# Mixture of experts: lists three ahead, first scatter as a plain store, dense additions before the sparse experts, first batch loaded at half of the last scatters

### What does this kernel compute?

```python
scores = softmax(xt @ Wr, axis=-1)                 # N = 4096 rows, 8 experts
G, idx = top_k(scores.T, 1024)                     # per expert
X_in = xt[idx]
h = gelu(einsum('ekd,edh->ekh', X_in, W1) + b1)
X_e = einsum('ekh,ehd->ekd', h, W2) + b2
out = zeros((N, D)).at[idx.reshape(-1)].add(G[..., None] * X_e)
x = x + gb * out                                   # end of block 0
h = layernorm(x) * (1 + ca) + sa                   # start of block 1
```

### Which lines change?

Lists are made three experts ahead instead of two: the third one-hot is formed before the loop, the third list after the first four matmuls of the first sparse expert. The first sparse expert's scatter stores instead of adding. The additions of the three dense chunks to X stand before the sparse experts and no longer before the last dense chunk. The last expert's scatters count on two semaphores, and the first batch is loaded when the first four of them have landed, the second when all have. The addition of the last dense chunk stands before the first batch's rows. The root of batch 0 is formed on VectorE by a bit shift and three Newton steps, not on GpSimd.

```diff
--- before.py
+++ after.py
@@ -1182,6 +1182,7 @@
     IT_OF = [ITS.index(rx + 1) for rx in range(NR)]
     LOOP = 3
     AHEAD = 2
+    LISTS = 3
     GATE = 2 * NS
     ST = sb("ST", [P, 2 * P])
     SCh, upper, upm, group = g.SCh, g.upper, g.upm, g.group
@@ -1248,6 +1249,7 @@
     R_rdy, l_ps, l_free, idx_rdy = sem("m_onehot"), sem("m_list_ps"), sem("m_list_copied"), sem("m_idx")
     gat = [[sem(f"m_gathered{i}_{h}") for h in range(2)] for i in range(4)]
     scat = sem("m_scattered")
+    low_ranks = sem("m_low_ranks_scattered")
     x_ps, x_cp, h_ps, h_cp, o_ps, o_cp, oT_ps, y_rdy = (sem("m_" + n) for n in
                                                         ("xT_ps", "xT_copied", "h_ps", "gelu", "out_ps", "out_copied",
                                                          "out_transposed", "y"))
@@ -1275,7 +1277,7 @@
             pool.wait_ge(idx_rdy, rx + 1)
             if rx >= 4:
                 pool.wait_ge(x_ps, 2 * (rx - 4) + 2)
-                pool.wait_ge(y_rdy, 2 * (rx - 4) + 2)
+                pool.wait_ge(y_rdy, 2 * LOOP + 2 * (rx - 4) + 2)
             for k in range(NS):
                 nc.gpsimd.indirect_dma_start(out=XG[rx % 4][:, k, :], out_offset=None, in_=g.d_tab,
                                              in_offset=bass.IndirectOffsetOnAxis(ap=idx[:, rx + 1, k:k + 1], axis=0)
@@ -1286,10 +1288,14 @@
                 pool.wait_ge(scat, 16 * NS * rx)
             for k in range(NS):
                 if k % 4 == 0:
-                    pool.wait_ge(y_rdy, 2 * rx + k // 4 + 1)
-                nc.gpsimd.indirect_dma_start(out=g.d_acc, out_offset=bass.IndirectOffsetOnAxis(ap=idx[:, rx + 1, k:k + 1], axis=0),
-                                             in_=Y[rx % 2][:, k, :], in_offset=None,
-                                             compute_op=ALU.add).then_inc(scat, 16)
+                    pool.wait_ge(y_rdy, 2 * LOOP + 2 * rx + k // 4 + 1)
+                place = bass.IndirectOffsetOnAxis(ap=idx[:, rx + 1, k:k + 1], axis=0)
+                if rx == 0:
+                    put = nc.gpsimd.indirect_dma_start(out=g.d_acc, out_offset=place, in_=Y[0][:, k, :], in_offset=None)
+                else:
+                    put = nc.gpsimd.indirect_dma_start(out=g.d_acc, out_offset=place, in_=Y[rx % 2][:, k, :], in_offset=None,
+                                                       compute_op=ALU.add)
+                put.then_inc(low_ranks if rx == NR - 1 and k < NS // 2 else scat, 16)
 
         for rx in range(AHEAD):
             gathers(rx)
@@ -1297,9 +1303,9 @@
             if rx + AHEAD < NR:
                 gathers(rx + AHEAD)
             scatters(rx)
-        pool.wait_ge(scat, 16 * NS * NR)
+        pool.wait_ge(low_ranks, 16 * NS // 2)
+        pool.wait_ge(scat, 16 * NS * NR - 16 * NS // 2)
         pool.drain()
-        g.first_root(pool)
         pool.wait_ge(g.computed, 3)
 
     def vector_part(dve):
@@ -1397,6 +1403,7 @@
         for rx in range(AHEAD):
             onehot(rx)
             index(rx)
+        onehot(AHEAD)
         V.tensor_tensor(gate0[:, :], sel[:, 0, :], g.SC[:, 0, :], ALU.mult)
 
         qk4 = g.w_qkv[:, 0:2 * D].rearrange("c (h d) -> c h d", d=DH)
@@ -1405,39 +1412,40 @@
         V.tensor_scalar(g.m1[:, :], g.mu[:, :], -1.0, 1.0, ALU.mult, ALU.add)
         def dense_outputs(c):
             for h in range(2):
-                dve.wait_ge(oT_ps, 2 * NR + 2 * c + h + 1)
+                dve.wait_ge(oT_ps, 2 * (c + (NR if c == LOOP else 0)) + h + 1)
                 for i in range(4):
                     t = NS * c + 4 * h + i
                     last = V.scalar_tensor_tensor(g.X[:, t, :], ps_o[h][:, P * i:P * i + P], gate0[:, t:t + 1], g.X[:, t, :],
                                                   ALU.mult, ALU.add)
                 last.then_inc(y_rdy, 1)
 
+        for c in range(LOOP):
+            dense_outputs(c)
         for it in range(LOOP, len(ITS)):
             e, j = ITS[it], it - LOOP
             rx = e - 1
             if e:
-                if rx + AHEAD < NR:
-                    onehot(rx + AHEAD)
-                    index(rx + AHEAD)
+                if rx == 0:
+                    index(AHEAD)
+                if rx + LISTS < NR:
+                    onehot(rx + LISTS)
+                    index(rx + LISTS)
                 for h in range(2):
-                    dve.wait_ge(oT_ps, 2 * rx + h + 1)
+                    dve.wait_ge(oT_ps, 2 * LOOP + 2 * rx + h + 1)
                     if rx >= 2 and h == 0:
                         dve.wait_ge(scat, 16 * NS * (rx - 1))
                     dve.wait_ge(gat[rx % 4][h], 16 * 4 * (rx // 4 + 1))
                     V.tensor_tensor(Y[rx % 2][:, 4 * h:4 * h + 4, :], ps_o[h][:, :].rearrange("p (k d) -> p k d", d=D),
                                     bc(XG[rx % 4][:, 4 * h:4 * h + 4, D + e:D + e + 1], [P, 4, D]),
                                     ALU.mult).then_inc(y_rdy, 1)
-            else:
-                for c in range(LOOP):
-                    dense_outputs(c)
             dve.wait_ge(gg_ps, j + 1)
             gate = [ps_l[:, GATE + D * k:GATE + D * k + D] for k in range(3)]
             V.tensor_copy(g.GG[:, j, :], gate[0])
             V.tensor_tensor(g.WPG[:, j, :], gate[1], g.w_proj[:, :], ALU.mult)
             V.tensor_tensor(g.BPG[:, j, :], gate[1], g.b_proj[:, :], ALU.mult)
             V.scalar_tensor_tensor(g.WVG[:, j, :], gate[2], 0.5, g.WT[:, 2, :], ALU.mult, ALU.mult).then_inc(gg_cp, 1)
+        dense_outputs(LOOP)
         g.first_rows(dve)
-        dense_outputs(LOOP)
         dve.drain().then_inc(g.computed, 1)
         dve.wait_ge(g.computed, 3)
 
@@ -1455,8 +1463,8 @@
                 pe.wait_ge(l_free, rx)
             if rx >= AHEAD:
                 pe.wait_ge(wT_cp, 1)
-            if rx > AHEAD:
-                pe.wait_ge(gg_cp, rx - AHEAD)
+            if rx > LISTS:
+                pe.wait_ge(gg_cp, rx - LISTS)
             for t in range(NTILE):
                 last = T_.matmul(ps_l[:, 0:2 * NS], R[rx % 2][:, t, :], A[:, rx + 1, t, :], start=(t == 0), stop=(t == NTILE - 1))
             last.then_inc(l_ps, 1)
@@ -1485,12 +1493,10 @@
         def second(it, h, c):
             if c == 0:
                 pe.wait_ge(h_cp, NC_DI * (2 * it + h + 1))
-                if it == len(ITS) - 1:
-                    pe.wait_ge(y_rdy, 2 * (NR + LOOP - 1) + h + 1)
-                elif it >= 1 and ITS[it - 1] == 0:
+                if it >= LOOP:
+                    pe.wait_ge(y_rdy, 2 * (it - 1) + h + 1)
+                elif it >= 1:
                     pe.wait_ge(o_cp, 2 * it - 1 + h)
-                elif it >= 1:
-                    pe.wait_ge(y_rdy, 2 * (ITS[it - 1] - 1) + h + 1)
             last = T_.matmul(ps_o[h][:, :], g.w2[:, ITS[it], c, :], H[h][:, c, :], start=(c == 0), stop=(c == NC_DI - 1))
             if c == NC_DI - 1:
                 last.then_inc(o_ps, 1)
@@ -1502,8 +1508,10 @@
             last.then_inc(oT_ps, 1)
 
         def dense_outputs_T(c, h):
-            if c < LOOP:
-                pe.wait_ge(y_rdy, 2 * (NR - 1 + c) + h + 1)
+            if c == 0:
+                pe.wait_ge(o_cp, 2 * (LOOP - 1) + h + 1)
+            elif c < LOOP:
+                pe.wait_ge(y_rdy, 2 * (c - 1) + h + 1)
             else:
                 pe.wait_ge(o_cp, 2 * len(ITS) - 1 + h)
             for k in range(4):
@@ -1524,7 +1532,7 @@
             last.then_inc(wT_ps, 1)
 
         def gates(b):
-            pe.wait_ge(l_free, min(b + AHEAD + 1, NR))
+            pe.wait_ge(l_free, min(b + LISTS + 1, NR))
             if b >= 1:
                 pe.wait_ge(gg_cp, b)
             for k, (l, c) in enumerate(((0, 5), (1, 2), (1, 5))):
@@ -1565,6 +1573,9 @@
         for k in range(42, 48):
             dense(k)
         mix_weights_T()
+        for c in range(LOOP):
+            for h in range(2):
+                dense_outputs_T(c, h)
         for h in range(2):
             rows_T(0, h)
         for it in range(LOOP, len(ITS)):
@@ -1574,8 +1585,10 @@
                     if ITS[it - 1] and e and h == 0 and c == 2:
                         outputs_T(it - 1, 1)
                     first(it, h, c)
-            if e and e - 1 + AHEAD < NR:
-                lists(e - 1 + AHEAD)
+                if e == 1 and h == 0:
+                    lists(AHEAD)
+            if e and e - 1 + LISTS < NR:
+                lists(e - 1 + LISTS)
             if it + 1 < len(ITS) and ITS[it + 1]:
                 for h in range(2):
                     rows_T(e, h)
@@ -1587,9 +1600,6 @@
                 outputs_T(it, 0)
             if e == NR:
                 outputs_T(it, 1)
-                for c in range(LOOP):
-                    for h in range(2):
-                        dense_outputs_T(c, h)
         for h in range(2):
             dense_outputs_T(LOOP, h)
         pe.drain().then_inc(g.computed, 1)
@@ -1619,7 +1629,7 @@
             act.wait_ge(o_ps, 2 * it + h + 1)
             if e:
                 if e >= 2:
```

(34 more changed lines are left out.)

### What does the profiler show before the change?

The page is one execution under the profiler, slowest core; times in us unless marked ns, Lnnn a source line. Parts: engine busy times, 40 slices in busy tenths (PEclk is TensorE's granted clock), DMA queues, the critical chain, the costliest instruction groups (busy, mean ns, idle before and its releaser), DMA issues.

```text
span 955.3 us, 16301 instructions
## 1 busy us (share of the span) xinstructions
PE 799.2 (84%) x5862; PEld 388.3 (41%) x5862; DVE 585.3 (61%) x1505; ACT 448.2 (47%) x726; POOL 407.7 (43%) x533
## 2 busy tenths in 40 slices
PE   4587999889898998898588898879984778999887
PEld 2232333333333334233234344434432445666555
DVE  3676767666767576725577433330338758888885
ACT  1002555554545464564222333333324768888763
POOL 6221012323232131121000578878755468886523
PEclk9757999999989899989698998889996989999999
DMA  5212354144433233121300233333330011111111
GB/s 128 70 37 41 74 143 100 35 100 145 98 62 90 68 79 80 27 82 50 112 0 1 47 41 45 44 43 45 33 45 23 5 26 26 25 34 25 25 27 34
DMA packets 69110, 52.88 MB, mean 55 GB/s; under 512 B 20640, under 2 KB 62056, under 8 KB 68456
## 3 DMA queue, kind: packets, MB, share of 16 engines
q1 hardware_dynamic: 59176, 44.28, 18.2%
q0 software_dynamic: 9856, 7.58, 6.2%
HBM read 31.76 MB, written 18.23 MB: 52 GB/s over the span
## 4 chain that ended last, share of the span: by engine, by line
PE 57%; DVE 20%; issue 6%; DMA 6%; ACT 4%; POOL 3%; SPq 2%; another core or an unknown queue 2%; POOLq 1%; DVEq 0%; ACTq 0%
PE bank L387 7%; PE bank L404 7%; DVE MX L793 6%; PE ps_o L1494 6%; PE ps_s L362 5%; PE ps_h L1482 4%; PE b1ps L1984 3%; PE b1ps L1995 3%; DVE R L1386 2%; PE bank L407 2%; PE ps_s L371 2%; DMA Q<-d_q 2%; PE b1ps L2008 2%; DVE hit L1324 1%
## 5 line engine op out<-in xcount | busy, mean ns | idle before, releaser
L793 DVE TENSOR_REDUCE MX<-bank 128x1 f32<-128x512 f32 (+3 forms) x352 | 215.6, 638 | 87.6 <-PE bank L407 84.0
L578 ACT ACTIVATE PR<-ps_s 128x1024 f32<-128x1024 f32 x160 | 158.9, 1023 | 156.5 <-PE ps_s L371 90.7
L404 PE MATMUL bank<-K,Q 96*128 96x512 bf16 (+3 forms) x512 | 134.6, 323 | 33.8 <-DVE MX L793 18.4
L404 PEld LDWEIGHTS bank<-K,Q 96*128 96x128 bf16 x512 | 44.5, 102 | 153.7 <-DVE MX L793 113.0
L362 PE MATMUL ps_s<-Q,K 99*128 99x512 bf16 x320 | 97.6, 394 | 2.0 <-DMA Q<-d_m 2.0
L1290 POOL DMA_INDIRECT d_acc<-Y,idx x56 | 87.7, 1566 | 20.4 <-issue 16.2
L407 PE MATMUL bank<-maskT,identb 128*128 128x128 bf16 (+2 forms) x352 | 91.6, 260 | 0.0
L387 PE MATMUL bank<-PR,VE 128*32 128x512 f32 x640 | 90.1, 637 | 0.0
L1280 POOL DMA_INDIRECT XG<-d_tab,idx x56 | 54.0, 965 | 82.3 <-DVE idx L1395 64.6
L1494 PE MATMUL ps_o<-H,w 128*128 128x512 f32 x176 | 86.2, 639 | 0.0
L1614 ACT ACTIVATE H<-ps_h,b1T 128x512 f32<-128x512 f32 x88 | 60.4, 687 | 47.2 <-PE ps_h L1482 38.4
(11 more groups left out here) (346 smaller groups left out, 1384.9 us busy)
## 6 DMA issues: line engine op xcount, KB each, us to landing
Q<-d_q SPq DMA_DIRECT2D x24, 384.0 KB
d_q<-qs SPq DMA_DIRECT2D x24, 128.0 KB, 2.3
X<-L_attn_x SPq DMA_DIRECT2D x8, 256.0 KB, 4.9
w<-L_ffn_W SPq DMA_DIRECT2D x8, 256.0 KB, 4.3
d_acc<-zrow SPq DMA_DIRECT2D x1, 2048.0 KB, 9.3
w<-L_ffn_W SPq DMA_DIRECT2D x1, 2048.0 KB, 9.2
AC<-d_acc SPq DMA_DIRECT2D x8, 256.0 KB, 2.9
d_y<-ysb SPq DMA_DIRECT2D x112, 18.0 KB
```

Source lines behind the costliest of these rows:

```text
L404: nc.tensor.matmul(ps_mx[G % 2][:, x * w:(x + 1) * w], Q[b % QB][0:KR, h, P * g:P * g + P], K[b % QB][0:KR, 0:w], start=(x == 0), stop=Fal ...
L578: nc.scalar.activation(PR[t % 2][:, 2 * half:2 * half + 2, :], ps_s[half][:, :].rearrange("p (a f) -> p a f", a=2), ACT.Exp, scale=DH ** - ...
L793: nc.vector.tensor_reduce(MX[b % 2][:, c:c + len(hs)], ps_mx[G % 2][:, 0:len(hs) * w].rearrange("p (x w) -> p x w", w=w), AX_X, ALU.max).t ...
```

### What were the times without the change?

| | |
|---|---|
| median of 3 runs | 960.49 us (954.43 to 964.02) |
| the profiled execution | 957.1 us, span 955.3 us |
| PE busy | 799.2 us (84%) |
| DVE busy | 585.3 us (61%) |
| ACT busy | 448.2 us (47%) |
| POOL busy | 407.7 us (43%) |
| granted TensorE clock, mean | 0.916 |

### Did it help?

Change in run time: +2.3%.

The changed kernel takes 979.75 us (median of 10 runs, 972.61 to 982.01); the kernel before, run beside it, 956.56 us (median of 10, 951.82 to 967.00). The ratio is 1.023, 95% interval 1.0189 to 1.0271: slower by 2.3%, where 962 us and a range of 953 to 972 had been forecast. The profiled execution of the changed kernel took 977.4 us, its span is 975.6.

A forecast was written before the change was run, and what follows sets the result against it. GpSimd's queue of indirect DMAs was taken as the bound: start plus 12, plain scatter minus 5, so about 7 us late; the end's gains left batch 1 2 to 3 us late, sum plus 2: 962 us, range 953 to 972.

The forecast's parts named there:

- GpSimd's queue of indirect DMAs sets the pace, and what counts is where it starts and ends: Sparse stage, 549.67 to 708.09 us: eight gathers take 10.0 us, and a scatter follows the gather before it at once.
- The first scatter moves from 559.67 to 571.5 us, plus 12: Start of sparse stage: third one-hot and dense additions delay the first iteration, and PE waits for the fourth one-hot; plus 12.
- A plain scatter costs what a gather costs, minus 5: First sparse expert's scatter: storing without adding saves 0.6 us on each of eight, minus 5.
- Later lists three ahead feed a queue that has no wait for a list, so they give nothing; the queue ends about 7 us late: GpSimd's queue after the first scatter: earlier later lists bring no gain, and the queue ends about 7 us late.
- The dense additions ahead of the sparse experts count among the losses: VectorE before the first sparse rows: 24 dense additions of 6.55 us, which PE must alternate with before transposing gathered rows.
- The end gives back about 7 us for batch 0 and 4 to 5 for batch 1: After the last scatters: half load minus 7.4, batch 0's normalisation begins about when it did, batch 1 comes 2 to 3 late.
- The sum, plus 2 us: Whole kernel: the late queue and the gains at the end together make it 2 us slower, 962 us.
- The strongest other way named: Wait for gathered rows: VectorE and PE absorb early dense additions, queue ends 5 us early, 950 us; no chance of its own.

### Why was the prediction wrong?

The main cause of the outcome is the list made three experts ahead. With lists two ahead again and all else as changed, the kernel took 962.66 us instead of 979.75, and the ratio to the kernel before fell from 1.023 to 1.0045. Its cost has two parts. One is order: the fourth one-hot and list stand in front of the first sparse expert's second layer. From the third list to the first scatter it was 10.9 us before, 24.5 in the changed kernel, and still 19.1 with the fourth list in time. The other, the larger, is that PE's semaphores behind a list product come late while GpSimd issues the gathers, by 5.2 us for the fourth list and 13.3 us for the fifth. With the gathers of the third and fourth expert held until those two lists had signalled, lists still three ahead, the ratio was 1.0084: about 1.5 of the 2.3% are these two late semaphores and what follows from them. Why the semaphores come late is open.

Point by point:

- *GpSimd's queue of indirect DMAs sets the pace, and what counts is where it starts and ends.* Right for the kernel before. In the changed one the queue itself has two holes, 13.97 and 16.69 us, and from the second scatters on it is as long as before (123.2 against 123.3 us).
- *The first scatter moves from 559.67 to 571.5 us, plus 12.* The profile has 571.63, but this is luck: its stage began 5.35 us earlier. Counted from the first list the scatter is 17.3 us later (54.9 against 37.6). The mechanism was right (PE waits for the fourth one-hot ahead of the second layer), and the size lacked the late semaphore: with the third expert's gathers held, 5.4 us of the 24.5 between third list and first scatter went away.
- *A plain scatter costs what a gather costs, minus 5.* Right for the scatters: 0.97 us and 0.30 of gap each, 10.2 us for eight where adding ones took 15.0. But the saving brought the next gathers forward onto the fifth list. With the first scatter adding again the kernel took 968.48 us, a ratio of 1.0151 instead of 1.023: the 5 us saved cost about 8 in this kernel, by ratios whose intervals overlap at their edge. With lists two ahead the saving goes another way: the next gathers then wait 4.19 us for the fourth list.
- *Later lists three ahead feed a queue that has no wait for a list, so they give nothing; the queue ends about 7 us late.* This is the step that failed: it put the price of the later lists at nothing. In the changed kernel they take much more than nothing. The fifth list's semaphore came 13.3 us after its matmuls, PE stood and came back at the lower of its two clock levels (granted 0.50 from 585 to 600 us), the second Y was 36.2 us behind the first instead of 20.4, and the queue ended 28.7 us late, counted from the first list. With the fourth expert's gathers held until that list had signalled, the second scatters again followed the first after 24.4 us. The queue can wait for a list, too: with the plain store and lists two ahead the fourth expert's gathers waited 4.19 us for theirs.
- *The dense additions ahead of the sparse experts count among the losses.* No net loss is shown. Moved back to their old place they left the ratio where it was within the noise: 1.0255 instead of 1.023 with lists three ahead, and 1.006 instead of 1.0045 with lists two ahead. They free the end, where they no longer stand before the last dense chunk: batch 0 is normalised 11.6 us after the last scatter with both moves undone, and 7.0 us with the lists alone put back.
- *The end gives back about 7 us for batch 0 and 4 to 5 for batch 1.* Batch 0 gained 4.0 us against the end of the queue. For batch 1 the addition on GpSimd gained 1.2 us, since it still waits for the last scatter and for GpSimd's drain of 7.09 us, and the scaled queries and keys of batch 0 behind both 4.3 us. The root on VectorE takes 3.0 us (15 operations, 734.74 to 737.69) where two operations on GpSimd had taken 1.4.
- *The sum, plus 2 us.* Measured plus 23. The strongest other way named, that the early additions are absorbed and the queue ends 5 us early at 950 us, did not come about either, not even with the lists two ahead again (962.66 us). With both moves undone and only the plain store and the new end left, the kernel took 966.75 us, a ratio of 1.006. In its trace the saving of the plain store is lost to the 4.19 us of wait for the fourth list, the first three lists take 4.9 us more, and the end 1.2 us more. Whether those 4.9 us belong to the edits or vary from run to run is open.

How the reading could have gone better: the kernel before already showed the sign. Its copies of the second, fifth, sixth and seventh lists have "remote" as what ended 3.9 to 6.1 us of idle. The longest is the second (6.13 us), the only one of the four that came in a run of gathers; the others came under scatters. The Trainium skill, "Perfetto Trace Analysis", section "DMA Instruction — SWDGE (GPSIMD)", says that a GpSimd DMA's profiled end is the end of descriptor generation and not of data movement. The traces agree: the last scatter keeps GpSimd busy for 1.57 us, from 729.89 us on, and lands 3.29 us after that start. So GpSimd's rows alone did not tell what was in flight.

### What carries over to other kernels?

A list, index or other product that is made earlier also changes what runs beside it. Before a saving on a queue is counted, ask which instruction of another engine the next transfers of that queue will now meet. Where a consumer starts long after the last record of its producer, with "remote" or an unknown queue as the releaser, treat that as a cost that can grow, and measure a stage from an event inside it, since the stage may begin several us apart in two profiles.

### What did the runs show of the hardware?

- PE's semaphores can come long after the records of its matmuls. Behind a list product (32 weight loads and 32 matmuls in about 1 us) they were 5.2 and 13.3 us late with gathers being issued by GpSimd, 2 to 5 us late under scatters for some lists and not at all for others. None was late where GpSimd was idle (the first and the third list before and after, copied 1.06 us after the end of R or right behind the matmuls). With the gathers held, the fourth list was not late at all and the fifth by about 2 us, and with the gathers 5 us later, behind adding instead of plain scatters, the fifth was not late either. So the lateness hangs on what GpSimd's queue does at that moment; by what path is not shown. Every execution timed here has a span and a granted clock from a trace, so no run tells whether the signals are as late when no trace is taken. The Trainium skill, "SBUF — State Buffer", section "Who interferes with whom", has the sentence "PE and ACT never wait on anyone." It speaks of SBUF ports; the list's matmuls took no longer here (0.97 us for 32, with gathers in issue or without), but their signals came late.
- For the fourth and the fifth list of the changed kernel, the three semaphores of the list and of the two groups of transposes behind it came 0.06 us apart, while their matmuls were recorded 0.4 us apart or more. This looks like finished work whose signals were kept back, which is a reading and not shown.
- After the long wait the granted clock was 0.50 and the second layer of the second expert took 10.1 us for its 16 matmuls, against 7.1 us at full clock. The Trainium skill, "TensorE: Matmul & The Clock Gate", section "Part 1: The HAM clock gate (the "warmup" mystery)", has an idle PE fall to 1.2 GHz; the trace agrees.
- An indirect DMA costs GpSimd 0.94 us as a gather, 0.97 as a plain scatter and 1.55 to 1.6 when it adds, and 0.30 us between two. GpSimd's drain behind them took 7.09 us before and after.
